# Half-sized openings of two expert stages, and layer 0's attention weights loaded from ScalarE

## The chip, the cores and the metric

One Trainium2 chip, one core of it. The metric is the time of one execution in device microseconds; the kernel before takes 1258.99 us, the median of 3 runs (1258.21 to 1260.54).

## What is computed

Four layers over x of 8 batches, 256 tokens each, 256 channels. `ctx` has the same shape.

```python
x = x + xattn0(layernorm(x), ctx)            # 16 heads of 16, softmax with a mask
x = x + ffn0(layernorm(x))                   # 8 experts, each takes its best 64 tokens of each batch
x = x + xattn1(layernorm(x), ctx)            # as above, with a time decay instead of the mask
x = x + ffn1(layernorm(x))                   # self-attention block, then 8 experts, top 2 per token

# ffn0: top_p, top_idx = top_k(softmax(x @ gate), 64) for each expert and batch
#       y = gelu(x[top_idx] @ w1[e]) @ w2[e] * top_p, added back at top_idx
# ffn1: h = x + self_attention(layernorm(x)); token -> its 2 best experts, at most 512 tokens each
#       y = (relu(buf @ w1[e] + b1[e]) @ w2[e] + b2[e]) * 0.8, weighted by the two gates
```

Each expert has 256 x 1024 and 1024 x 256 weights (1 MB each in float32) and 512 slots in both stages.

## The kernel before

Five engines run five programs that meet at semaphores; each engine takes its instructions in the written order. TensorE (PE) does all products, ScalarE (ACT) reads PSUM banks and does exponentials and Gelu, VectorE (DVE) does maxima, norms and routing, GpSimd (POOL) does reciprocal roots, splits and all gathers and scatters by index, and SyncE (SP) issues nearly all plain loads and stores.

**Attention** (`attention_rounds_0`, `attention_rounds_12`) is a software pipeline over batches: a turn prepares batch n+3 (`lp`: norm), projects batch n+2 (`la`), takes maxima of scores of n+1 (`ls`) and finishes batch n (`lc`), with the output product and the router one turn later (`lo`). Projections are float32; the projected queries and keys are split into bfloat16 parts by ACT and POOL, stored (`parked`) and loaded again as stacked rows (STK), on which scores run.

**The start.** SP issues x of batch 0, the constants `cfs` (identity and small tables), `cbs`, TD and CD, all counted by one semaphore `s_const` (64). Then, in turn -3 of `body`, ctx and mask of batch 0; then `load_attn(0)` (L491 to L496): WQKV (768 KB, key, query and value weights in one transfer), BQK, BV, WO, BO, counted by `s_w[0]` (80); then the other x. PE waits for `s_const`, and in its first projecting turn for `s_w[0]` >= 80, before it turns batch 0's normed rows (L1555), projects keys and then queries (`project`, L1477), then values (L1485). DVE waits for the same count before `quarter_bias`, POOL before `add_output_bias`. The normed rows need a reciprocal root by POOL (L649), which POOL reaches behind its constants (L654 to L660).

**Layer 0's expert stage.** DVE turns the positions of the chosen tokens into one-hot blocks, `mark(e)` (L1292), PE matches them, 16 small products each (L1659), and DVE reads row numbers and probabilities out, `find(e)` (L1299, L1300). The order is mark one ahead of find, for e = 0 to 7. POOL gathers the 512 rows of an expert in four transfers of 128 rows (`inputs_0`, L718), as soon as `v_find` is e + 1. PE waits for all eight finds, then turns expert 0's rows (`turn_inputs`, L1672, 8 transposes), multiplies them by W1 (`hidden`, L1684: 8 column blocks of 2 products with 512 columns, two records each in float32, 32 in all), turns expert 1's rows and goes on: `hidden(e + 1)`, then the four outputs of e (L1699), with the turn of e + 2 before the last of them. ACT copies the turned rows (`turned`, L909 or L911) and applies Gelu (L926) or Relu with a bias (L928). `pieces()` writes this order out, and AT, the count of the piece in it, gives every wait its value. The last two experts of layer 0 are already worked in halves of 256 slots (`halved`), so that attention of the next layer can begin among them.

**The last expert stage.** The router's probabilities become two picks per token (PICK, DVE). PE counts with two products, `tri` (running counts) and ONES (totals), both float32 (L1738, L1739); DVE makes slot numbers from them (L1376 to L1404), one-hot blocks (L1407 to L1416), PE the token of each slot (L1746), POOL gathers by it. Between them DVE also multiplies the probabilities by the picks (`picked(G12)`, L1376 and L1378), which only the gates need; PE's gate products (L1752) come behind `hidden(8)`.

## Time and profile before

| | |
|---|---|
| median of 3 runs | 1258.99 us |
| the profiled execution's own time | 1260.48 us |
| its span in the trace | 1258.2 us |
| PE busy | 1091.7 us (87%) |
| DVE, ACT, POOL busy | 595.6, 415.3, 404.0 us |
| mean granted clock | 0.936 |

The profile page gives busy times over the span, and the span in 40 slices. A slice says how full an engine was, not whether the end waited for it; the chain of waits does. The stretches named below are read from the timeline, where each instruction has its start, its length and, in brackets, how long its engine stood before it and what ended that.

### The profile page before, as it was taken

What the parts mean: (1) busy time and instruction counts of PE and PEld (TensorE: products, weight loads), DVE (VectorE), ACT (ScalarE), POOL (GpSimd) and SP (SyncE); (2) the same over time, 40 slices, a digit from 0 to 9 for tenths busy, and PEclk for the clock granted to TensorE, in tenths of its full rate; (3) what the DMA queues carried; (4) which work ended last, traced back from release to release, by engine and by line L of the source; (5) the groups of instructions that cost most, each with busy time, mean ns of one, the idle gap of its engine ahead of it and who ended that gap; (6) DMA issues with size and microseconds to landing.
All of it is one profiled execution on the core that took longest, in us unless ns stands there. A gap on an engine that the chain in (4) does not pass through costs nothing.

```text
span 1258.2 us, 18559 instructions
## 1 busy us (share of the span) xinstructions
PE 1091.7 (87%) x6616; PEld 734.5 (58%) x6616; DVE 595.6 (47%) x2176; ACT 415.3 (33%) x576; POOL 404.0 (32%) x352
## 2 busy tenths in 40 slices
PE   3699998837999999979999999889887289999995
PEld 3356565424666688846666666556553146666665
DVE  4677876563000000266777766878775701111111
ACT  2254444312222211324443445544543032222220
POOL 4353433005143444322211223323320141344433
PEclk9699999867999999979999999999988589999998
DMA  6734554422144333462343322345362032434421
GB/s 178 194 90 132 139 138 115 147 63 72 58 153 149 125 126 101 121 160 86 110 113 108 78 77 77 102 123 132 93 177 86 30 96 68 142 126 120 135 80 39
DMA packets 94640, 140.29 MB, mean 111 GB/s; under 512 B 17560, under 2 KB 74719, under 8 KB 94548
## 3 DMA queue, kind: packets, MB, share of 16 engines
q1 hardware_dynamic: 85332, 114.52, 31.8%
q0 software_dynamic: 9216, 24.58, 6.3%
q8 instruction: 53, 0.87, 0.3%
q14 instruction: 39, 0.32, 0.1%
HBM read 103.41 MB, written 35.66 MB: 111 GB/s over the span
## 4 chain that ended last, share of the span: by engine, by line
PE 70%; DVE 13%; issue 6%; ACT 4%; DMA 4%; POOL 1%; SPq 1%; POOLq 0%; DVEq 0%; ACTq 0%
PE PTT L1684 18%; PE PS L1699 8%; PE PO L1536 8%; PE PS L1477 6%; PE PTT L1521 5%; DVE JUNK L1175 4%; PE PS L1500 4%; PE PM L1699 4%; PE PO L1699 4%; PE PS L1485 3%; PE PM L1561 3%; ACT XINT L870 2%; PE PTT L1519 2%; PE PTT L1526 2%; DVE MX L1170 2%
## 5 line engine op out<-in xcount | busy, mean ns | idle before, releaser
L1684 PE MATMUL PTT<-YALL,WREG 128*128 128x512 f32 (+1 forms) x576 | 227.9, 555 | 3.7 <-issue 2.9
L870 ACT ACTIVATE XINT<-PTT 128x1024 f32<-128x1024 f32 x192 | 191.4, 1025 | 109.4 <-PE PTT L1521 74.7
L1500 PE MATMUL PS<-STK 96*128 96x256 bf16 x768 | 144.1, 290 | 47.2 <-DVE MX L1175 28.0
L1684 PEld LDWEIGHTS PTT<-YALL,WREG 128*128 128x128 f32 x576 | 111.1, 194 | 112.0 <-issue 108.2
L649 POOL TENSOR_TENSOR RSTD<-VE,POWH 128x2 f32<-128x2 f32 x48 | 34.4, 716 | 392.2 <-DVE VE L1010 391.9
L1521 PE MATMUL PTT<-STK 99*128 99x256 bf16 (+1 forms) x768 | 142.0, 284 | 20.6 <-ACT XINT L870 15.5
L1500 PEld LDWEIGHTS PS<-STK 96*128 96x128 bf16 x768 | 58.6, 101 | 128.7 <-DVE MX L1175 62.4
L1699 PE MATMUL PS<-WREG,STK 128*128 128x256 f32 x512 | 113.0, 379 | 0.0
L1521 PEld LDWEIGHTS PTT<-STK 99*128 99x128 bf16 (+1 forms) x768 | 74.6, 101 | 59.4 <-ACT XINT L870 26.0
L1175 DVE CUSTOM_DVE_ANT_0 JUNK<-PS,XINT 128x256 bf16<-128x256 f32 x256 | 94.2, 418 | 31.2 <-PE PS L1500 29.5
L1699 PEld LDWEIGHTS PS<-WREG,STK 128*128 128x128 f32 x512 | 97.4, 190 | 18.2 <-issue 5.7
L1536 PE MATMUL PO<-XINT,VA 128*32 128x256 f32 x1536 | 107.4, 399 | 0.7 <-DVE YALL L1047 0.7
L1175 DVE CUSTOM_DVE_ANT_0 JUNK<-PS,YALL 128x256 bf16<-128x256 f32 x256 | 93.6, 418 | 19.6 <-issue 14.6
L1170 DVE TENSOR_REDUCE MX<-PS 128x2 f32<-128x512 f32 x128 | 83.2, 672 | 10.8 <-PE PS L1500 10.5
L1047 DVE STREAM_TRANSPOSE YALL<-PO 128x256 f32<-128x256 f32 x96 | 43.1, 449 | 85.8 <-PE PO L1536 84.4
L1317 DVE SCALAR_TENSOR_TENSOR YALL<-PS,PSLOT,YALL 128x256 f32<-128x256 f32 x16 | 7.7, 483 | 152.5 <-PE PS L1699 124.4
L926 ACT ACTIVATE STK<-PTT 128x512 f32<-128x512 f32 (+1 forms) x80 | 40.9, 512 | 106.5 <-PE PTT L1684 106.5
L697 POOL TENSOR_TENSOR XINT<-XINT,QKP 128x1024 f32<-128x1024 f32 x24 | 51.1, 2130 | 71.0 <-ACT QKP L832 51.0
L928 ACT ACTIVATE STK<-PTT,B1S 128x512 f32<-128x512 f32 x64 | 44.0, 687 | 88.9 <-PE PTT L1684 88.9
L1327 DVE TENSOR_TENSOR YALL<-PS,XINT 128x256 f32<-128x256 f32 x16 | 6.8, 425 | 135.4 <-PE PS L1699 135.4
L1536 PEld LDWEIGHTS PO<-XINT,VA 128*32 128x32 f32 x1536 | 41.2, 112 | 39.8 <-issue 20.4
L1526 PE MATMUL PTT<-cbs,TDI 128*128 128x256 bf16 x384 | 63.0, 272 | 0.0
(195 smaller groups left out, 1613.2 us busy)
## 6 DMA issues: line engine op xcount, KB each, us to landing
WREG<-in_w SPq DMA_DIRECT2D x32, 1024.0 KB, 6.2
query_key_parts<-QKP SPq DMA_DIRECT2D x24, 768.0 KB, 3.7
STK<-query_key_parts SPq DMA_DIRECT2D x96, 192.0 KB, 3.5
STK<-query_key_parts SPq DMA_DIRECT2D x96, 128.0 KB, 3.5
STK<-query_key_parts SPq DMA_DIRECT2D x96, 64.0 KB, 3.8
YALL<-in_ctxT SPq DMA_DIRECT2D x16, 256.0 KB, 3.1
WQKV<-in_wqkv SPq DMA_DIRECT2D x3, 768.0 KB, 5.1
Xall<-in_x SPq DMA_DIRECT2D x8, 256.0 KB, 6.7
```

The costliest lines, as they stand in the source:

```text
L697: nc.gpsimd.tensor_tensor(QKFLAT, QKFLAT, QKP[0], ALU.subtract).then_inc(g_split, 1)
L870: nc.scalar.activation(PT[pr % 4].rearrange("p h a t -> p (h a t)"), PTT[pr % 2][:, :, :].rearrange("p h k -> p (h k)"), ACT.Exp).then_inc ...
L928: ins = nc.scalar.activation(dst[:, f, :], src, ACT.Relu, bias=B1S[:, e - NE, f:f + 1])
L1170: ins = nc.vector.tensor_reduce(MX[:, a, 2 * hp:2 * hp + 2], bank, AX.X, ALU.max)
L1175: ins = nc.vector.tensor_tensor_reduce(out=JUNK[:, a, h], in0=bank[:, h, :], in1=BMK[t.next().par][:, 0, a, :] if ls == 0 else DECAY[:, a, :],
L1477: ins = mm(bk[:, mt * T:(mt + 1) * T], WQKV[r][:, w, a, mt * P:(mt + 1) * P], src[:, a, :], start=(a == 0), stop=(a == CT - 1))
L1500: ins = mm(bk[:, h * T:(h + 1) * T], QS[q.par][0:KSTK, 2 * hp + h, a * P:(a + 1) * P], KS[q.par][0:KSTK, 2 * hp + h, :], start=True, stop= ...
L1521: ins = mm(bk[:, a, :], KS[t.par][0:rows, 2 * pr + h, a * P:(a + 1) * P], QS[t.par][0:rows, 2 * pr + h, :], start=(lc == 2 or (lc == 1 and ...
L1526: ins = mm(flat.rearrange("p (x t) -> p x t", t=P)[:, 0:4:3, :], TDI[:, i, :], corr, start=False, stop=True, skip_group_check=True)
L1536: ins = mm(PO[32 * g:32 * g + 32, 0:T], VA[t.par][:, a, 4 * j + g, :], PT[(2 * j + g // 2) % 4][:, g % 2, a, :], start=(a == 0), stop=(a = ...
L1684: ins = mm(PTT[k % 4 // 2][:, k % 2, 0:cols.stop - cols.start], W1[par][:, c, f * P:(f + 1) * P], ZT[par][:, c, cols], start=(c == 0), sto ...
L1699: ins = mm(bk[:, 0:C], src[:, f, at:at + P], W2[par][:, f, :], start=(f == 0), stop=(f == FT - 1))
```

## The change

Three groups of edits, as one diff.

1. *Start.* ACT issues layer 0's attention weights at the very beginning: key weights and BQK (`s_k0`), query weights (`s_q0`), value weights, BV, WO, BO (`s_w[0]`, now 64). SP no longer issues them; it issues ctx of batch 0 third. `cfs` has its own semaphore `s_cf`. PE waits for `s_cf` only, then for each weight where it is used. POOL casts the triangle to bfloat16 (`TRI`) among its constants.
2. *Openings.* Experts 0 and 8 are turned and multiplied in two halves of 256 slots. In layer 0, PE matches experts 0 and 1, does the first half, matches 2 and 3, does the second half, matches 4 to 7 and turns expert 1; DVE marks and finds 0 and 1, then marks 2 to 7, then finds them.
3. *ScalarE tables and routing.* One-element activations (`WARM`) call Exp at the start, Gelu ahead of layer 0's experts, Exp behind them. PICK, ONES and the triangle are bfloat16, the totals are counted first, and `picked(G12)` moves behind the slot numbers.

```diff
-            yield from (("t", 0), ("h", 0), ("t", 1))
+            yield from (("t", 0, 0), ("h", 0, 0), ("t", 0, 1), ("h", 0, 1), ("t", 1))
...
-            sp.dma_start(cfs[:, :], cf).then_inc(s_const, 16)
+            sp.dma_start(cfs[:, :], cf).then_inc(s_cf, 16)
+            sp.dma_start(CTX[0], ctxT[0].rearrange("(a p) t -> p a t", p=P)).then_inc(s_ctx[0], 16)
...
-                    load_attn(0)
...
-            pool.wait_ge(s_const, 64)
+            pool.wait_ge(s_cf, 16)
...
+            nc.gpsimd.tensor_copy(TRI[:, :], tri).then_inc(g_const, 1)
...
-                    pool.wait_ge(s_w[lp], 80)
+                    pool.wait_ge(s_w[lp], 64 if lp == 0 else 80)
...
+            first = wqkv[0].rearrange("w (a p) c -> p w a c", p=P)
+            act.dma_start(WQKV[0][:, 1, :, :], first[:, 1]).then_inc(s_k0, 16)
+            act.dma_start(BQK[0][:, :, :], bqk[0]).then_inc(s_k0, 16)
+            act.dma_start(WQKV[0][:, 0, :, :], first[:, 0]).then_inc(s_q0, 16)
+            act.dma_start(WQKV[0][:, 2, :, :], first[:, 2]).then_inc(s_w[0], 16)
+            act.dma_start(BV[0][:, :], bv[0].partition_broadcast(P)).then_inc(s_w[0], 16)
+            act.dma_start(WO[0][:, :, :], wo[0]).then_inc(s_w[0], 16)
+            act.dma_start(BO[0][:, :], bo[0].partition_broadcast(P)).then_inc(s_w[0], 16)
+            act.wait_ge(s_cf, 16)
+            nc.scalar.activation(WARM[:, :], cst("slot"), ACT.Exp)
...
+            nc.scalar.activation(WARM[:, :], cst("token")[:, 0:1], ACT.Gelu)
...
-            turned(0)
-            hidden(0)
+            for half in range(2):
+                turned(0, half)
+                hidden(0, half)
             turned(1)
...
             hidden(NE - 1, 1)
+            nc.scalar.activation(WARM[:, :], cst("slot"), ACT.Exp)
             attention_rounds_12(act, body)
...
-            mark(0)
-            for e in range(NE):
-                if e + 1 < NE:
-                    mark(e + 1)
+            for e in range(2):
+                mark(e)
+                find(e)
+            for e in range(2, NE):
+                mark(e)
+            for e in range(2, NE):
                 find(e)
...
-            picked(G12[:, :, :], PICK, PRR.unsqueeze(1).to_broadcast([P, 2, NT, NE]))
-            dve.wait_ge(p_rte, 2)
+            dve.wait_ge(p_rte, 1)
             s.step(nc.vector.tensor_copy(TOT, PS[1][:, 0:2 * NE * NT].rearrange("p (k i e) -> p k e i", k=2, i=NT)))
...
+            picked(G12[:, :, :], PICK, PRR.unsqueeze(1).to_broadcast([P, 2, NT, NE]))
             s.step(nc.vector.tensor_scalar(FIT[:, :, :], LS[:, :, :], float(SLOT), None, ALU.is_le))
...
-            pe.wait_ge(s_const, 64)
+            pe.wait_ge(s_cf, 16)
...
+                if isinstance(q.n, int) and q.n == 0:
+                    pe.wait_ge(s_k0 if w == 1 else s_q0, 32 if w == 1 else 16)
...
+            match(0)
+            match(1)
+            turn_inputs(0, 0)
+            hidden(0, 0)
+            match(2)
+            match(3)
+            turn_inputs(0, 1)
+            hidden(0, 1)
+            for e in range(4, NE):
+                match(e)
+            turn_inputs(1)
             pe.wait_ge(v_find, NE)
             pe.wait_ge(v_found, NE)
-            turn_inputs(0)
-            hidden(0)
-            turn_inputs(1)
...
-            mm(PS[0][:, 0:2 * NT * NE], tri, picks, start=True, stop=True).then_inc(p_rte, 1)
+            pe.wait_ge(g_const, 9)
             mm(PS[1][:, 0:2 * NT * NE], ONES[:, :], picks, start=True, stop=True).then_inc(p_rte, 1)
+            mm(PS[0][:, 0:2 * NT * NE], TRI[:, :], picks, start=True, stop=True).then_inc(p_rte, 1)
...
-            turn_inputs(NE)
-            hidden(NE)
+            for half in range(2):
+                turn_inputs(NE, half)
+                hidden(NE, half)
             gates()
```

## Rows read from the trace of the kernel before

**Rows 1.** The page: the chain that ended last, shares of the span by engine.
```profile
PE 70%; DVE 13%; issue 6%; ACT 4%; DMA 4%; POOL 1%; SPq 1%; POOLq 0%; DVEq 0%; ACTq 0%
```

**Rows 2.** Timeline of the start: start us, us, engine, line, tiles, count [idle, releaser].
```profile
6.14 0.45 POOL L654 TENSOR_SCALAR LOWS<-cfs 128x64 f32<-128x64 f32 x2 [5.18 <-DMA YALL<-in_cd]
...
8.29 0.73 DVE L1015 TENSOR_SCALAR XINT<-Xall,MV,RSTD 128x256 f32<-128x256 f32 x2 [3.35 <-POOL RSTD L649]
...
13.75 1.26 POOL L674 TENSOR_TENSOR Xall<-Xall,BO 128x512 f32<-128x512 f32 x1 [5.50 <-DMA BO<-in_bo]
...
13.76 1.09 PE L1555 MATMUL PS<-cfs,XINT 128*128 128x128 f32 x4 [13.76 <-DMA BO<-in_bo]
...
21.97 2.13 POOL L697 TENSOR_TENSOR XINT<-XINT,QKP 128x1024 f32<-128x1024 f32 x1 [4.12 <-ACT QKP L832]
```

**Rows 3.** Windows of the start: stretch, five engines' busy time, granted clock, DMA share, GB/s.
```profile
2.00:6.00 4.00, 0.00 (x0) 0.00 (x0) 2.22 (x8) 0.00 (x0) 0.00 (x0) 1.00 0.83 261
6.00:14.00 8.00, 0.24 (x1) 0.27 (x2) 0.91 (x3) 0.00 (x0) 2.20 (x8) 1.00 0.92 246
```

**Rows 4.** Timeline: the slot search ahead of layer 0's expert stage.
```profile
281.48 2.36 DVE L1292 TENSOR_TENSOR XINT<-cfs,XINT 128x1024 bf16<-128x1024 f32 x2
...
282.85 0.59 PE L1659 MATMUL PS<-XINT 128*64 128x4 bf16 x16 [1.74 <-DVE XINT L1292]
...
286.63 1.01 POOL L718 DMA_INDIRECT YALL<-normed_rows_of_batches,ROWI  x1 [0.30 <-issue]
```

**Rows 5.** Timeline: the opening of layer 0's expert stage.
```profile
293.00 1.94 PE L1672 MATMUL PTT<-cfs,YALL 128*128 128x128 f32 x8 [0.45 <-DVE ROWI L1299]
...
295.71 16.77 PE L1684 MATMUL PTT<-YALL,WREG 128*128 128x512 f32 x32 [0.77 <-ACT YALL L909]
...
314.18 13.97 PE L1684 MATMUL PTT<-YALL,WREG 128*128 128x512 f32 x32 [0.83 <-issue]
```

**Rows 6.** Chain of waits: one half-expert's hidden products in mid-stage (start, us, what).
```profile
456.53 6.91 PE PTT L1684 x32
```

**Rows 7.** Windows: the slices in which the granted clock rises in the two openings.
```profile
301.00:302.00 1.00, 1.00 (x3) 0.49 (x2) 0.00 (x0) 0.00 (x0) 0.89 (x1) 0.83 0.39 115
1018.00:1019.00 1.00, 1.00 (x3) 0.38 (x2) 0.00 (x0) 0.47 (x1) 0.94 (x1) 0.93 0.44 131
```

**Rows 8.** Timeline of ScalarE and PE, end of layer 0's experts, then layer 1's first exponential.
```profile
512.70 0.38 ACT L926 ACTIVATE STK<-PTT 128x256 f32<-128x256 f32 x1 [0.48 <-PE PTT L1684]
513.21 0.58 ACT L851 COPY XINT<-PS 128x512 f32<-128x512 f32 x1
...
514.66 1.89 PE L1477 MATMUL PS<-XINT,WQKV 128*128 128x256 f32 x8
...
561.70 1.28 ACT L870 ACT_TABLE_LOAD   x1
563.00 1.02 ACT L870 ACTIVATE XINT<-PTT 128x1024 f32<-128x1024 f32 x1
...
564.08 0.39 PE L1521 MATMUL PTT<-STK 105*128 105x256 bf16 x2 [0.84 <-ACT XINT L870]
```

**Rows 9.** Timeline: VectorE in the routing of the last layer.
```profile
988.68 0.43 DVE L1376 TENSOR_TENSOR XINT<-XINT 128x256 f32<-128x256 f32 x1
...
989.97 0.42 DVE L1384 COPY XINT<-PS 128x256 f32<-128x256 f32 x1 [0.41 <-PE PS L1739]
```

**Rows 10.** Timeline: the opening of the last expert stage.
```profile
1005.09 1.01 POOL L718 DMA_INDIRECT YALL<-normed_rows,ROWI  x1 [0.31 <-issue]
...
1007.88 0.48 PE L1672 MATMUL PTT<-cfs,YALL 128*128 128x128 f32 x1 [0.71 <-DMA YALL<-normed_rows,ROWI]
...
1013.91 16.07 PE L1684 MATMUL PTT<-YALL,WREG 128*128 128x512 f32 x32 [0.91 <-issue]
...
1029.82 1.52 PE L1752 MATMUL PM<-XINT 128*128 128x96 bf16 x32
...
1033.39 13.97 PE L1684 MATMUL PTT<-YALL,WREG 128*128 128x512 f32 x32 [1.15 <-issue]
```

More of the change, by code:

```diff
@@ L458, in halved, with opening, turned_at @@
             return NE - 2 <= e < NE
-        def turned_at(e):
-            return AT["t", e] + CT
+        def opening(e):
+            return e % NE == 0
+        def turned_at(e, half=1):
+            return (AT["t", e, half] if opening(e) else AT["t", e]) + CT
         def hidden_at(e):
-            return (AT["h", e, 1] if halved(e) else AT["h", e]) + FT
+            return (AT["h", e, 1] if halved(e) or opening(e) else AT["h", e]) + FT
         def out_at(e, st):
@@ L472, in hidden_part @@
         def hidden_part(e, half):
-            return ht[:, e % 2] if half is None else ht[:, half, :, 2 * P * (e % 2):2 * P * (e % 2) + 2 * P]
+            if half is None:
+                return ht[:, e % 2]
+            if opening(e):
+                return ht[:, 0, :, 2 * P * half:2 * P * half + 2 * P]
+            return ht[:, half, :, 2 * P * (e % 2):2 * P * (e % 2) + 2 * P]
         @block.sync
@@ L512, in body @@
                         load_sums(3)
-                if lp is not None and lp < 2:
+                if lp is not None and lp < 2 and not (isinstance(z.n, int) and z.n == 0):
                     held(p_a, 4 * (z.n - 1))
@@ L901, in _, with turned @@
             nc.scalar.copy(part(1), REST).then_inc(a_topk, 1)
-            def turned(e):
+            nc.scalar.activation(WARM[:, :], cst("token")[:, 0:1], ACT.Gelu)
+            def turned(e, half=None):
+                cols = slice(0, SLOT) if half is None else slice(SLOT // 2 * half, SLOT // 2 * half + SLOT // 2)
                 for c in range(CT):
-                    k = AT["t", e] + c
+                    k = AT[("t", e) if half is None else ("t", e, half)] + c
                     act.wait_ge(p_h, k + 1)
-                    src = PTT[k % 4 // 2][:, k % 2, :]
+                    src = PTT[k % 4 // 2][:, k % 2, cols]
                     if e < NE:
-                        ins = nc.scalar.copy(ZT[e % 2][:, c, :], src)
+                        ins = nc.scalar.copy(ZT[e % 2][:, c, cols], src)
                     else:
-                        ins = nc.scalar.activation(ZT[e % 2][:, c, :], src, ACT.Identity,
+                        ins = nc.scalar.activation(ZT[e % 2][:, c, cols], src, ACT.Identity,
                                                    bias=LNP[:, 3, c:c + 1], scale=LNP[:, 2, c:c + 1])
@@ L916, in hidden @@
                 if e >= 2:
-                    act.wait_ge(p_y, out_at(e - 2 if half is None else NE - 4 + half, 3))
-                if e == NE:
+                    act.wait_ge(p_y, out_at(NE - 4 + half if halved(e) and half is not None else e - 2, 3))
+                if e == NE and half == 0:
                     act.wait_ge(s_b1, 16)
@@ L947, in _ @@
             nc.scalar.activation(HID[:, :, 0, :], OHH, ACT.Identity, scale=cst("token")[:, 0:1]).then_inc(a_high, 1)
-            turned(NE)
-            hidden(NE)
+            for half in range(2):
+                turned(NE, half)
+                hidden(NE, half)
             turned(NE + 1)
@@ L1237, in body @@
                     dve.wait_ge(p_a, 4 * q.n + 4)
+                    if first and q.n == 0:
+                        dve.wait_ge(s_w[0], 64)
                     wait(dve, p_pv, QUADS * (q.n - 1))
@@ L1482, in values @@
                 kv = XNT if la == 2 else CTX[q.par]
+                if isinstance(q.n, int) and q.n == 0:
+                    pe.wait_ge(s_w[0], 64)
                 for tk in range(TT):
@@ L1651, in _, with match @@
             pe.wait_ge(g_part, 2 + TT)
-            for e in range(NE):
+            def match(e):
                 pe.wait_ge(v_mark, e + 1)
@@ L1661, in _, with turn_inputs @@
                 ins.then_inc(p_find, 1)
-            def turn_inputs(e):
+            def turn_inputs(e, half=None):
                 par = e % 2
                 for c in range(CT):
-                    k = AT["t", e] + c
+                    k = AT[("t", e) if half is None else ("t", e, half)] + c
                     wait(pe, a_h, k - 3)
-                    for st in range(ST):
+                    for st in range(ST) if half is None else range(2 * half, 2 * half + 2):
                         if c == 0:
@@ L1753, in gates @@
                 ins.then_inc(p_gate, 1)
-            turn_inputs(NE)
-            hidden(NE)
+            for half in range(2):
+                turn_inputs(NE, half)
+                hidden(NE, half)
             gates()
```

37 lines of the change are left out of this document (26 added, 11 removed).

## The prediction

> **What bounds the kernel now.** I read the chain of waits first: PE holds 70% of it [rows 1], so time is won only where PE stands or works at the lower level of its clock, or where every engine waits for one. The timeline shows four such places. At the start PE's first instruction is at 13.76 us, released by BO, the last of layer 0's weights, while the normed rows it needs were ready at 8.29 + 0.73 = 9.02 [rows 2]. Ahead of layer 0's experts PE stands behind the marks and finds of all eight [rows 4, 5]. In the last routing DVE waits for a count [rows 9]. Ahead of the last experts PE waits for 512 gathered rows [rows 10]. Both expert openings run slowly at first: 16.77 and 16.07 us [rows 5, 10], where two halves at full clock take 2 x 6.91 = 13.82 [rows 6]; so they lose 2.95 and 2.25 us. The granted clock goes from 0.50, that is 1.2 GHz, to 1.00, that is 2.4 GHz, at about 301.3 and 1018.1 [rows 7], 5.6 and 4.2 us into the products.
>
> The sum is made against the profiled execution: span 1258.2, own time 1260.48, which is 1.49 above the median of 1258.99.
>
> **Start.** PE now needs `cfs`, the normed rows, then ctx and the key weights. POOL began its constants at 6.14, released by the last of the four constant loads (CD); constants, the root and the norm end at 9.02, 2.88 later [rows 2]. The new cast of the triangle is one more POOL instruction of 128 columns, which I price at 0.45 by the two instructions of 64 columns that take 0.45 [rows 2] (bounds 0.2 and 0.9). PE then starts 2.88 + 0.45 + 0.07 = 3.4 us after `cfs` lands. When does it land? The loads moved 261 GB/s from 2 to 6 us [rows 3]. Ahead of `cfs`' end stand x (256 KB), `cfs` (308 KB) and as much of ACT's key and query weights, 1.13 MB or so: 2 + 1.13/0.26 = 6.3 us; if the two issuers overlap better at the start, 5.1. I take 5.9. PE starts at 9.3 instead of 13.76: -4.5 us (5.1 gives -5.3; 7.9, two us of contention more, gives -2.5).
>
> Does the lead survive? Key and query products start cold as now, and the values behind them, some 6 us after PE's start and so at about 15.5, need BO's load, the seventh of ACT's. All loads through the second batch's x are 2.7 MB: at 246 GB/s [rows 3] they are in by 2 + 11 = 13. POOL has bias addition of 1.26 behind BO [rows 2], the mask conversion and batch 1's root behind that, 4 us in all, and the first split was at 21.97 [rows 2], so it is wanted at 17.5: 13 + 4 = 17 just fits. This is thin cover; BO at 15 would give back 1.5 us. ACT's seven issues and its Exp load end before the turned rows want ACT. The later rounds follow each other by data only, so I keep the 4.5.
>
> Beside that: the Trainium skill, "DMA: Bandwidth & Descriptors", section "Issuing engines are not separate DMA queues", says that transfers from all issuers run on the same 16 DMA engines and interleave, so that spreading them saves issue time only. This speaks against the change as a gain of bandwidth; I count on order alone, and the trace agrees that little bandwidth is free (DMA share 0.92 from 6 to 14 us [rows 3]). It is behind the first rival.
>
> **Layer 0's opening.** Mark 0 alone ends at 281.48 + 1.18, its 16 small products take 0.59 [rows 4], and find 0 comes 0.3 us sooner than now. The second gather starts at 286.63 [rows 4], so now 286.35, and lands 2.8 later, as 1005.09 to 1007.88 in the other stage [rows 10]: 289.1. Two more transposes behind it at the lower level (1.94/8 = 0.24 each [rows 5]), 0.24 for the last of the first column block, ACT's copy of 256 columns at 0.38 [rows 8] and two semaphores: first half at 290.5 instead of 295.71. It takes 6.91 plus half of the time till the clock rises; after 4.2 to 5.6 us, so +2.1 to 2.8 [rows 7], I take 2.4: end 299.8. Then matches 2 and 3, which are now on PE's path: 0.59 each at the lower level, 0.3 if it all halves, I take 0.5, 1.0 in all; the half turn 0.45; the hand-over to ACT and back 0.65 (now 0.83 for the full size [rows 5]): second half at 301.9, end 308.8. Matches 4 to 7 2.0, turn of expert 1 0.87, hand-over 0.83: 312.5 instead of 314.18. That is -1.7; with matches at 0.59 and 2.95 lost to the clock it is -0.6; I take -1.3. DVE's finds 4 to 7, each shorter than a match, lie under the matches and the turn; without that cover they cost about 1.5. The gathers of expert 2, which now wait for find 2 at about 301, stand behind eight gathers and four of sums on POOL at 1.3 each, so till about 301 anyway, and their rows are wanted only some 30 us later. Bounds +0.5 and -2.5.
>
> **ScalarE tables.** The load for Gelu leaves the opening, where ACT stood waiting for slow products anyway: 0. The load for Exp of 1.28 stood between ACT's last query bank and the first exponential (561.70), and PE waited 0.84 for that [rows 8]; it goes: -1.0, between PE's 0.84 and ACT's 1.3. It now follows the last Gelu, at 512.70 + 0.38, and ends with its own activation at 514.6; ACT's copy of the turned rows, which began at 513.21, then ends 0.58 later at 515.2, and the queries, which began at 514.66 [rows 8], start 0.5 late. What queues behind it on ACT are the key and query banks and the first split, for which POOL waits, so +0.5 counts in full. Net -0.5 (bounds +0.5 and -1.3).
>
> The Trainium skill's "ScalarE: Activation LUTs", section "What ACT_TABLE_LOAD costs", gives 1283 ns for the load and about 1380 more for a drain. Here Exp starts at 563.00, 1.30 after the load began [rows 8], so the trace shows no drain. By the page both ends would grow by 1.4: net -0.5 again, about.
>
> **Routing.** DVE's copy of the totals moves from 989.97 to where the second product began, 988.68 [rows 9], if the bfloat16 totals count is done by then. One product and one sum of 0.43 each stand between the picks and that point, so PE has 0.9 us for one product of 256 columns, where PE now does both counts in float32, two records each, by 989.9, 2.1 after the picks: -1.3 (bounds -0.9 and -1.5). The moved product and sum, 0.9 us, delay the gates' blocks, which PE wants only behind the second half, some 15 us later: 0.
>
> **Last opening.** Not counting the 1.3: row block 1 is turned at 1007.88 + 0.48, its second column block 0.5 later, ACT's half bank with scale 0.5 and a semaphore: first half at 1009.6 instead of 1013.91. + 6.91 + 2.4 = 1018.9; half turn 0.45 and hand-over 0.85: 1020.2; + 6.91 = 1027.1; gates 1.4 [rows 10], turn 0.9, hand-over 1.15: 1030.5 instead of 1033.39 [rows 10]. -2.9 (a clock that rises 1.5 us later and a hand-over of 1.2 give -1.8; a rise 1 us sooner with shorter hand-overs -4.0). The fourth gather lands some 3 us behind the second, well under the first half's 9.
>
> Sum: -4.5 - 1.3 - 0.5 - 1.3 - 2.9 = -10.5. 1260.48 - 10.5 = 1249.98 for a run like the profiled one, and 1258.99 - 10.5 = 1248.5 for the median, which I predict.
>
> **Rivals.**
>
> *Transfers bind the start.* ACT's loads share engines with x and `cfs`, as that page says, and `cfs` lands when nearly two thirds of the 2.45 MB of first loads are in, at 2 + 1.6/0.25 = 8.5 us. For it: the DMA share. Against it: `cfs` is second on its queue. PE starts at 11.9, -1.9; total -7.9: 1251.1.
>
> *Halving gains nothing.* The matches stay at 0.59, the clock rises later since the first half starts colder, hand-overs take 1.2: layer 0's opening 0, the last one -1.5, start as forecast: -7.8, 1251.2. For it: 3 us of matches were free under DVE's marks and are no longer. Against it: PE starts its products 5.2 us earlier.
>
> *The start does not reach the end.* The lead is taken back before scores of batch 0, by POOL behind BO or by the parked parts: -6.0, 1253.0. Against it: nothing in that stretch has a fixed time once the loads are in.
>
> *Slower.* PE stands between the halves, and the clock falls back or never rises in either: each opening then loses 13.8 instead of 2.4, 11.4 more, twice 22.8; with the rest, +12.3: 1271.3. It decides from 10.5 us of extra loss, 21 us of products at the lower level more than forecast. Against it: the first half alone holds PE for 9 us without a pause, and the clock rose after 5.6 and 4.2; and gaps of 0.83 and 1.15 between stages let it not fall.
>
> **How the numbers follow.** Forecast 0.58; transfers 0.14, halving 0.12, no lead 0.07, slower 0.03, and 0.06 for a mixture that comes out within 0.2% or above. Faster by over 0.2% (2.5 us, about what a measurement of this kernel can tell from no change): 0.92; within 0.04; slower 0.04. The forecast's own terms add up to -5.2 to -14.6 at their ends, all at once; for 8 in 10 I take 1245.0 to 1253.2, which holds the first three rivals.
>
> **What would show it.** PE's first transpose at 8.5 to 10, released by DVE or `cfs`; first scores near 33 instead of 37.5; the first half's products 5 us ahead of the present start relative to mark 0, of 9.3 us, and expert 1's products 314.18 - 281.48 - 1.3 = 31.4 us after mark 0 begins; no table load in front of the first exponential of layer 1; the copy of totals 0.9 us after the last pick; the last stage's second expert 2.9 us nearer to the end of the token search. Wrong would be PE's first instruction behind 12, the clock at 0.50 in a second half, or an end above 1253.2.

## The result and the profile after

The changed kernel took 1244.22 us (median of 4 runs, 1242.43 to 1244.95) against 1258.60 (4 runs, 1258.07 to 1260.54): ratio 0.9889, 95% interval 0.9865 to 0.9912, that is -14.0 us (-17.0 to -11.1). Forecast was -10.5, so 1248.5, with 1245.0 as the low end, 0.8 above what was measured. Two later measurements gave 0.9911 (0.9879 to 0.9942) and 0.9891 (0.9866 to 0.9916); over all three, 15 runs of the changed kernel have a median of 1244.95 and 75 of the kernel before 1258.66: -13.7. The direction held; a quarter of the measured gain was not in the forecast.

The profiled executions differ by 15.1 us of span (1258.2 to 1243.1). The page's chain by engine is as in [rows 1] (PE 70%, DVE 12% in place of 13%): shares don't show 1%. What does is the difference between the starts of the same instruction in the two timelines:

| stretch | after minus before at its end | its part | forecast |
|---|---|---|---|
| start, to the first rounds' end (239 us) | -3.9 | -3.9 | -4.5 |
| last round of layer 0's attention (247) | -6.0 | -2.1 | none |
| layer 0's opening, to expert 1 (314) | -7.3 | -1.3 | -1.3 |
| layer 1's opening behind the Exp load (517) | -6.7 | +0.6 | +0.5 |
| scatter and gather of expert 6 (531) | -8.8 | -2.1 | none |
| first round of layer 1's attention (557) | -9.7 | -0.9 | none |
| first exponential of layer 1 (581) | -11.0 | -1.2 | -1.0 |
| last routing (994) | -12.2 | -1.3 | -1.3 |
| last opening, to expert 9 (1033) | -15.3 | -3.1 | -2.9 |

The start, in the timeline of the changed kernel (start us, us, engine, line, tiles, count, [idle, releaser]), against [rows 2]:

```profile
5.86 0.45 POOL L667 TENSOR_SCALAR LOWS<-cfs 128x64 f32<-128x64 f32 x2 [4.90 <-DMA cfs<-in_cf]
...
9.08 1.08 PE L1603 MATMUL PS<-cfs,XINT 128*128 128x128 f32 x4 [9.08 <-DVE XINT L1052]
...
14.14 1.26 POOL L688 TENSOR_TENSOR Xall<-Xall,BO 128x512 f32<-128x512 f32 x1 [5.93 <-DMA BO<-in_bo]
...
18.23 2.12 POOL L711 TENSOR_TENSOR XINT<-XINT,QKP 128x1024 f32<-128x1024 f32 x1
```

`cfs` lands at 5.9 and PE starts at 9.08, as forecast (5.9 and 9.3). But the last of the weights, BO, is in at 14.14, where 13 was counted, and the first split at 18.23, where 17.5 was wanted: a lead of 4.68 at PE's start is 3.74 there.

Layer 0's opening in the timeline, against [rows 4, 5]:

```profile
285.18 9.75 PE L1733 MATMUL PTT<-YALL,WREG 128*128 128x256 f32 x32 [0.55 <-ACT YALL L939]
...
295.14 0.40 PE L1708 MATMUL PM<-XINT 128*64 128x4 bf16 x16
...
296.69 7.14 PE L1733 MATMUL PTT<-YALL,WREG 128*128 128x256 f32 x32 [0.56 <-issue]
...
306.89 2.38 PE L1733 MATMUL PTT<-YALL,WREG 128*128 128x512 f32 x5 [0.92 <-ACT YALL L939]
```

The first half takes 9.75 (forecast 9.3), the second 7.14, so it runs at full clock; matches cost 0.40 each and partly overlap. From mark 0 (275.48) to expert 1 it is 31.4 us, as forecast. Windows of the rise of the clock (stretch, busy time of PE, PEld, DVE, ACT and POOL, granted clock, DMA share, GB/s), against [rows 7]:

```profile
290.00:291.00 1.00, 1.00 (x5) 0.85 (x4) 0.00 (x0) 0.35 (x1) 0.70 (x2) 0.77 0.18 70
1000.00:1001.00 1.00, 1.00 (x5) 0.84 (x4) 0.00 (x0) 0.13 (x1) 0.92 (x1) 0.78 0.48 123
```

It rises 5.3 and 3.1 us into the products (before 5.6 and 4.2), but under half-size work. The last opening, against [rows 10]:

```profile
997.34 8.67 PE L1733 MATMUL PTT<-YALL,WREG 128*128 128x256 f32 x32 [0.73 <-issue]
...
1007.53 7.14 PE L1733 MATMUL PTT<-YALL,WREG 128*128 128x256 f32 x32 [1.09 <-issue]
...
1018.08 2.38 PE L1733 MATMUL PTT<-YALL,WREG 128*128 128x512 f32 x5 [1.15 <-issue]
```

ScalarE around its Exp load, against [rows 8], in the timeline:

```profile
505.81 1.28 ACT L973 ACT_TABLE_LOAD   x1
507.10 0.20 ACT L973 ACTIVATE WARM<-cfs 128x1 f32<-128x1 f32 x1
507.21 0.57 ACT L879 COPY XINT<-PS 128x512 f32<-128x512 f32 x1
...
507.92 1.97 PE L1521 MATMUL PS<-XINT,WQKV 128*128 128x256 f32 x8 [0.39 <-ACT XINT L879]
...
552.05 1.02 ACT L898 ACTIVATE XINT<-PTT 128x1024 f32<-128x1024 f32 x1 [0.26 <-PE PTT L1572]
```

The queries wait 0.39 for the late copy; the first exponential at 552.05 has no load ahead of it. The load and its own activation hold ACT for 1.40, as long as the load of 1.28 and a one-element activation take. The Trainium skill's "ScalarE: Activation LUTs", section "What ACT_TABLE_LOAD costs", adds a drain of about 1380 ns to the load; this trace shows none.

Now the terms that the forecast had not. The -0.9 at 557 us is a shorter stretch at the low clock (1.4 us less lost to it, as defined below). The larger ones: the first is a level of the clock. Kernel before, timeline of PE, end of layer 0's attention; then its window from 239 to 247 us:

```profile
241.45 0.61 PE L1519 MATMUL PTT<-YALL,cbs 128*128 128x512 bf16 x1 [2.01 <-DMA STK<-NMT]
241.85 0.64 PE L1521 MATMUL PTT<-STK 99*128 99x256 bf16 x2
```

```profile
239.00:247.00 8.00, 5.99 (x24) 3.01 (x23) 2.59 (x8) 2.26 (x3) 0.69 (x1) 0.57 0.37 106
```

The same place in the changed kernel, and its window:

```profile
237.79 0.38 PE L1567 MATMUL PTT<-STK 99*128 99x256 bf16 x2 [2.22 <-DMA STK<-NMT]
238.01 0.38 PE L1565 MATMUL PTT<-YALL,cbs 128*128 128x512 bf16 x1
```

```profile
238.00:246.00 8.00, 7.71 (x71) 4.23 (x70) 1.18 (x3) 5.73 (x7) 0.47 (x1) 1.00 0.72 242
```

Behind a wait of about 2 us the clock is at 1.2 GHz in the one and at 2.4 GHz in the other, though the wait is longer in the other.

The second is the gather that waits for expert 6's scattered sums. Before, then after, in POOL's timeline:

```profile
526.72 0.98 POOL L724 DMA_INDIRECT sums_of_batches<-YALL,ROWI  x1 [0.30 <-issue]
531.30 1.04 POOL L718 DMA_INDIRECT YALL<-sums_of_batches,ROWI  x1 [3.60 <-DMA sums_of_batches<-YALL,ROWI]
```

```profile
520.06 0.98 POOL L738 DMA_INDIRECT sums_of_batches<-YALL,ROWI  x1 [0.30 <-issue]
522.54 1.05 POOL L732 DMA_INDIRECT YALL<-sums_of_batches,ROWI  x1 [1.50 <-DMA sums_of_batches<-YALL,ROWI]
```

3.60 against 1.50 us for the same transfer.

### The profile page after: what moved, and what is told of

Same layout as the page of the kernel before. It is cut to its first block, busy times and chain, and to the rows that moved or that the text cites. A ratio compares the mean times of both kernels' runs of the same rounds, so it can differ in the third digit from the quotient of the medians.

```text
span 1243.1 us, 18698 instructions
## 1 busy us (share of the span) xinstructions
PE 1083.8 (87%) x6656; PEld 743.4 (60%) x6678; DVE 595.5 (48%) x2176; ACT 420.1 (34%) x599; POOL 408.2 (33%) x353
## 3 DMA queue, kind: packets, MB, share of 16 engines
q1 hardware_dynamic: 83972, 113.21, 31.9%
## 4 chain that ended last, share of the span: by engine, by line
PE 70%; DVE 12%; issue 6%; ACT 4%; DMA 4%; POOL 1%; ACTq 0%; SPq 0%; POOLq 0%; DVEq 0%
PE PTT L1733 18%; PE PS L1748 8%; PE PO L1582 8%; PE PS L1521 6%; PE PTT L1567 5%; DVE JUNK L1212 4%; PE PS L1546 4%; PE PM L1748 4%; PE PO L1748 4%; PE PS L1531 3%; PE PM L1609 3%; ACT XINT L898 2%; PE PTT L1572 2%; DVE MX L1207 2%; PE PTT L1565 2%
## 5 line engine op out<-in xcount | busy, mean ns | idle before, releaser
L1733 PEld LDWEIGHTS PTT<-YALL,WREG 128*128 128x128 f32 x640 | 124.0, 195 | 100.8 <-issue 92.7
L1567 PE MATMUL PTT<-STK 99*128 99x256 bf16 (+1 forms) x768 | 140.1, 281 | 26.3 <-ACT XINT L898 15.1
L1207 DVE TENSOR_REDUCE MX<-PS 128x2 f32<-128x512 f32 x128 | 83.2, 672 | 10.6 <-PE PS L1546 10.3
L956 ACT ACTIVATE STK<-PTT 128x256 f32<-128x256 f32 (+1 forms) x88 | 42.3, 481 | 107.0 <-PE PTT L1733 107.0
L958 ACT ACTIVATE STK<-PTT,B1S 128x512 f32<-128x512 f32 (+1 forms) x72 | 46.1, 640 | 87.0 <-PE PTT L1733 87.0
```

The lines of the kernel that those rows point to most:

```text
L958: ins = nc.scalar.activation(dst[:, f, :], src, ACT.Relu, bias=B1S[:, e - NE, f:f + 1])
L1207: ins = nc.vector.tensor_reduce(MX[:, a, 2 * hp:2 * hp + 2], bank, AX.X, ALU.max)
L1567: ins = mm(bk[:, a, :], KS[t.par][0:rows, 2 * pr + h, a * P:(a + 1) * P], QS[t.par][0:rows, 2 * pr + h, :], start=(lc == 2 or (lc == 1 and ...
L1733: ins = mm(PTT[k % 4 // 2][:, k % 2, 0:cols.stop - cols.start], W1[par][:, c, f * P:(f + 1) * P], ZT[par][:, c, cols], start=(c == 0), sto ...
```

## The experiments

Each group of runs had its own runs of the kernel before: medians 1258.27, 1259.05, 1258.66 and 1258.83 (15 to 20 runs each, 1250.87 to 1262.52 in all). "Lost to the clock" below is the sum over slices of 1 us of (1 - granted clock) times PE's busy time.

**1. Both kernels again (`b_again`, `a_again`).** No edit.

> The kernel before, run once more with a profile. The comparison of the two profiles leaves two gains that no edit names: 2.1 us around 239 to 247 us, where TensorE ran 5 us at 1.2 GHz behind a wait of 2.0 us for a row load, and 2.7 us around 525 to 552 us, where the scatters of experts' rows landed 5.1 us after their start instead of 2.4. Theory A (chance of the run, not the change): this profile shows at least one of the two stretches as in the changed kernel, so the span is 1 to 4 us shorter than 1258.2. Theory B (this program always has them at these places, and the shift of the start moved it out of them): both stretches as before, span 1258 within 0.7.

> The changed kernel once more. Theory A: one of the two stretches, or both, appears in its slow form in this profile (span up to 1247) or in some of its runs, and the times scatter over 3 us or more. Theory B: both in the fast form, 1243 to 1245 us, 14.3 us below the kernel before.

The kernel before: 1255.41, span 1253.2. Its trace has the fall at 238 to 247 us (2.5 us lost to the clock; 2.7 in the first) and the late landing (3.37 us). The changed kernel: 1247.73 (5 runs), ratio 0.9911 (0.9879 to 0.9942); no fall, a wait of 1.51. Over these two pairs neither difference looked like an accident; the third profile of the changed kernel (7, `a_third`) has the fall again. What else varies by run is short falls of the clock from 760 to 975 us: 11.5 us lost in the first trace of before, 8.1 in the second, and over all traces from 4.9 to 14.2. They go a long way to the scatter of some 9 us.

How much one pair of profiles is worth shows when the same stretches are measured in more of them: five profiles of the kernel before (two as it is, three with empty instructions in it, see 6) and three of the changed kernel (us; the last columns are the difference of the means and the forecast).

| stretch | before, 5 profiles | changed, 3 profiles | difference | forecast |
|---|---|---|---|---|
| start to POOL's first split | 20.69 to 22.68 | 18.23, 19.08, 18.93 | -3.1 | -4.5 |
| to mark 0, over all of layer 0's attention | 258.9 to 259.7 | 257.3, 257.8, 262.0 | -0.2 | none |
| to expert 1's products | 32.7 to 32.9 | 31.4, 31.4, 31.4 | -1.4 | -1.3 |
| to expert 6's second scatter | 212.5 to 212.8 | 213.2, 213.2, 213.2 | +0.6 | +0.5 |
| to the gather behind it | 2.5 once, else 4.4 to 4.6 | 2.5, 2.5, 2.5 | -1.6 | none |
| to layer 1's first exponential | 30.0 to 31.8 | 29.5, 29.4, 29.6 | -1.4 | -1.0 |
| to the last token search's products | 432.5 to 437.8 | 434.1, 434.9, 430.9 | -1.8 | -1.3 |
| from their end to expert 9's products | 30.6 to 31.1 | 28.0, 29.2, 29.5 | -1.9 | -2.9 |
| to the end | 224.8 to 225.1 | 225.0, 225.9, 225.3 | +0.5 | none |

The sum is -10.4, against -15.1 in the first pair and -13.7 between the medians of all timed runs. That this comes near the forecast is no proof of it: the start and the last opening gave less than forecast, the landing gave 1.6 that the forecast had not, and with so few profiles of kernels that scatter by 9 us the 3.3 us between -10.4 and -13.7 can't be placed in a stretch.

**2. Start alone (`s_start`), openings alone (`o_open`).** Of the diff ahead of the prediction the first group, without the bfloat16 triangle, or the second. A few lines of each:

```diff
+            act.dma_start(WQKV[0][:, 1, :, :], first[:, 1]).then_inc(s_k0, 16)
+            act.dma_start(BQK[0][:, :, :], bqk[0]).then_inc(s_k0, 16)
...
-            pe.wait_ge(s_const, 64)
+            pe.wait_ge(s_cf, 16)
```

```diff
-            turn_inputs(NE)
-            hidden(NE)
+            for half in range(2):
+                turn_inputs(NE, half)
+                hidden(NE, half)
...
```

> The kernel before with the start alone changed (ScalarE issues layer 0's weights, own counts for the tables, the key and the query weights; no table loads by hand, no bf16 triangle). My sum had -4.5 us; the two profiles show 3.75 to 4.25 at the start: 1254.7. Theory A: -3.9 and chance, 1253.5 to 1256. Theory B (the lead in time moves the program out of the two slow stretches): -3.9 - 2.1 and perhaps - 2.7, so 1250 to 1252.6.

> The kernel before with the half-sized openings of experts 0 and 8 and the new order of marks, finds and matches alone. By the sum -1.3 - 2.9 = -4.2, by the profiles -1.3 - 3.1 = -4.4: 1254.3. Theory A: the stretch at 239 to 247 us, which lies ahead of every edit of this kernel, is slow or fast as chance has it. Theory B: it is slow as in the kernel before, since nothing ahead of it has changed. If the openings hold more than the profiles say (4.4), as a third way, the time is under 1252.5.

Start alone: 1251.30 (10 runs), ratio 0.9951 (0.9932 to 0.9970), -6.2 us (-8.6 to -3.8). Openings alone: 1249.85 (10 runs), 0.9934 (0.9915 to 0.9953), -8.3 (-10.7 to -5.9). The forecast's -4.5 for the start lies within; its -4.2 for both openings does not. The trace of the start alone has the fall and a wait of 3.39 for the landing; that of the openings alone has neither (1.48). -4.2 and the landing's -2.1 are -6.3, within the interval. But that trace, whose own time of 1250.08 is near the median, also says that not all of the -8.3 comes from the openings: mark 0, ahead of which nothing of this edit runs, begins at 277.94 us in it and at 279.55 to 281.85 in the five profiles of the table in 1. Against their means it has -1.0 at the start, -2.2 from there to mark 0 (no fall of the clock), -1.4 and -2.0 in the two openings and -1.6 at the landing. Whether the first two come by chance of the execution or by the changed program is open.

**3. Tables and routing alone (`wr`).**

```diff
+            nc.scalar.activation(WARM[:, :], cst("slot"), ACT.Exp)
...
-            picked(G12[:, :, :], PICK, PRR.unsqueeze(1).to_broadcast([P, 2, NT, NE]))
...
+            picked(G12[:, :, :], PICK, PRR.unsqueeze(1).to_broadcast([P, 2, NT, NE]))
...
-            mm(PS[0][:, 0:2 * NT * NE], tri, picks, start=True, stop=True).then_inc(p_rte, 1)
...
+            mm(PS[0][:, 0:2 * NT * NE], TRI[:, :], picks, start=True, stop=True).then_inc(p_rte, 1)
...
```

> The kernel before with two parts of the change alone: the exponential's table loaded ahead of layer 1's rounds, and the routing's edits. By my terms -0.5 and -1.3 us, so 1.8 us below the kernel before; in the profile the first exponential at 581 us has no table load ahead (-1.2 us), layer 1's opening queries wait for ScalarE (+0.6 us), and the last opening's first half starts 1.3 us sooner against its last round. Rival: that the whole effect of the change outside start and openings is nothing, 1258 to 1259 us. What the two together have beyond 3 us would be a term that none of mine has.

1259.88 (10 runs), ratio 1.0011 (0.9996 to 1.0027), -0.5 to +3.4 us. The steps stand in the trace at their forecast size: against before, the start of a layer-1 round goes from +0.91 to -0.48 us over the first exponentials, and the routing from +0.72 to -0.58. The time shows nothing of the -1.8, and the interval shuts it out. That trace was 2.1 us behind the kernel before at 240 us already, 1.3 of it behind a longer fall of the clock at 215 to 223, so there the clock took what the two parts gave. A part is in the last opening, too. Before, then in `wr`, in POOL's timeline, with PE's first products behind it (before: 1013.91 [rows 10]):

```profile
1006.40 1.15 POOL L718 DMA_INDIRECT YALL<-normed_rows,ROWI  x1 [0.30 <-issue]
```

```profile
1005.82 2.04 POOL L721 DMA_INDIRECT YALL<-normed_rows,ROWI  x1 [0.31 <-issue]
...
1014.19 15.88 PE L1690 MATMUL PTT<-YALL,WREG 128*128 128x512 f32 x32 [0.92 <-issue]
```

The third gather of expert 8's rows takes 0.9 us longer beside DVE's gate blocks (1005.76 to 1009.26 there), as only the fourth does in the kernel before (1.97, the blocks at 1005.45 to 1008.95). It is one that the first products wait for: they need all four gathers where the opening is whole, and start 12.47 us behind the search's last product in place of 11.61: of the 1.3 of the routing 0.4 is left. With the opening in halves the first products need two gathers only and start 7.3 us behind the search, with the routing's edits or without (7.22 to 7.28 in the changed kernel's three profiles, 7.22 in `o_open`). What remains of the difference between -1.8 and the measured time stays open. The three parts alone add up to -6.2 - 8.3 + 1.4 = -13.1, near the whole, but each of them is uncertain by about 2 us.

**4. Is BO's landing what the start lost? (`x_hold`).**

```diff
...
+                    sp.dma_start(CTX[1], ctxT[1].rearrange("(a p) t -> p a t", p=P)).then_inc(s_ctx[1], 16)
+                    held(s_w[0], 64)
                     for i in range(2, NB):
...
```

> The changed kernel with x of batches 2 to 7 issued by SyncE only when layer 0's weights have all landed, and ctx of batch 1 ahead of them. Theory E: BO landed at 14.1 us instead of my 13 because six loads of x, issued from 5.6 us on, share the DMA engines with it, and GpSimd's queue behind BO held the first split back by 0.6 us; here BO lands at 10 to 12 us, the first split follows the cast at once (about 17.6 instead of 18.2) and the start is 0.6 us shorter. Rival: the slow query products (clock at 1.2 GHz till 15.4) set the split, BO is no matter: split at 18.0 or later. If x comes too late for batch 2's norm (wanted at 27), the end is later instead.

1246.15 (6 runs), 0.9908 (0.9880 to 0.9936). Its timeline:

```profile
12.87 1.26 POOL L690 TENSOR_TENSOR Xall<-Xall,BO 128x512 f32<-128x512 f32 x1 [4.66 <-DMA BO<-in_bo]
...
13.37 2.75 PE L1523 MATMUL PS<-XINT,WQKV 128*128 128x256 f32 x8
...
18.15 2.13 POOL L713 TENSOR_TENSOR XINT<-XINT,QKP 128x1024 f32<-128x1024 f32 x1 [1.19 <-ACT QKP L859]
```

BO comes 1.27 us sooner than in the first profile of the changed kernel, where the forecast had it (13), and the split 0.08 sooner: the queries take 2.75 (2.20 there), and the split now waits for ACT's cast behind them. But the length of the queries goes by the moment at which the clock rises, which is 15.1 us in this profile, 14.0 in that one, and anything from 12.3 to 15.2 in the others of the changed kernel and its variants. The profile to compare with is `a_again`, where it rises at 15.2:

```profile
13.38 2.78 PE L1521 MATMUL PS<-XINT,WQKV 128*128 128x256 f32 x8
...
15.01 1.26 POOL L688 TENSOR_TENSOR Xall<-Xall,BO 128x512 f32<-128x512 f32 x1 [6.80 <-DMA BO<-in_bo]
...
19.08 2.12 POOL L711 TENSOR_TENSOR XINT<-XINT,QKP 128x1024 f32<-128x1024 f32 x1
```

Beside queries as slow, the split is 0.93 sooner in `x_hold`. In all three profiles of the changed kernel the split comes 4.1 us behind BO, which lands at 14.14, 15.01 and 14.86. So BO's landing is what the start lost, 0.7 to 1.6 us of it, and slow queries stand close behind as a second bound. The time is no shorter than the changed kernel's by more than the scatter.

**5. The table load behind ScalarE's turns (`l_late`).**

```diff
-            nc.scalar.activation(WARM[:, :], cst("slot"), ACT.Exp)
-            attention_rounds_12(act, body)
+            def body_12(t, *layers):
+                body(t, *layers)
+                if t.n == NB - 2:
+                    nc.scalar.activation(WARM[:, :], cst("slot"), ACT.Exp)
+            attention_rounds_12(act, body_12)
```

> The changed kernel with the one-element Exp, which loads the table, not directly behind the last Gelu but behind ScalarE's first projecting turn of layer 1, where it waits 3.9 us for TensorE. By the profiles the load in its first place holds back the copy of the turned rows and costs 0.4 to 0.6 us, so the queries begin 0.39 us sooner behind the keys (no wait of TensorE there) and the time is 0.5 us shorter than the changed kernel's; if the lost half microsecond is hidden by GpSimd's queue, no difference at all.

In the trace the keys start at 508.20 and the queries at 509.93:

```profile
508.20 1.89 PE L1526 MATMUL PS<-YALL,WQKV 128*128 128x256 f32 x8
509.93 1.89 PE L1526 MATMUL PS<-XINT,WQKV 128*128 128x256 f32 x8
```

1.73 behind, where it is 507.92 - 505.64 = 2.28 in the changed kernel: the 0.55 is the load. The time, 1245.68 (4 runs), 0.9903 (0.9871 to 0.9935), can't tell 0.55 us.

**6. What makes the landing late? (`n_pe40`, `n_pool40`, `a_pe118`, `n_pe40b`).** In the slow landings a packet of a queue that brings instructions starts 1.1 to 1.8 us behind the second scatter (528.5 in before), in the fast ones it lies 3.7 to 10.5 us ahead of it (509.8 after). Empty instructions should move it: 40 on PE in the kernel before (`n_pe40`, and the same program again as `n_pe40b`), 40 on POOL (`n_pool40`), and 118 on PE in the changed kernel (`a_pe118`).

```diff
+            for _ in range(40):
+                pe.nop(nofuse=True)
```

> The kernel before with 40 empty instructions in TensorE's program ahead of its first wait, where it stands idle for 13.7 us anyway; nothing else. In three traces (the kernel before twice, the start alone) the two scatters of expert 6's last rows land 4.9 to 5.1 us after issue with an instruction load of queue q8 right behind them; in three others (the changed kernel twice, the openings alone) they land in 2.4 us and that load is 10 us earlier. Theory C: the load brings TensorE's program, and its place follows the count of TensorE's instructions; then the load comes some us earlier here, the landing is about 2.4 us and the span 2 us shorter. Theory D: the load belongs to another engine: place and landing as before, 4.9 to 5.1.

> The kernel before with 40 empty instructions in GpSimd's program ahead of its first wait for data. Theory C (TensorE's program): scatters land 4.9 to 5.1 us after issue, as before. Theory D (GpSimd waits for its own program): the load moves and they land in 2.4 us.

> The changed kernel with 118 empty instructions on TensorE at its start, before the wait for the constants. Forty of them in the kernel before moved the packet of TensorE's instructions from 1.8 us behind expert 6's second scatter to 3.7 us ahead of it, and the next gather waited 1.49 us in place of 3.60. Theory that a packet of TensorE's code between the scatters and the gather is what makes them land late: in the changed kernel the packet at 544.4 comes some 118*54/40 = 160 instructions sooner, near 521.5, behind the second scatter at 520, and the gather, which waits 1.50 us, waits 3.3 to 3.6 us; where the packet misses that place by more than 1.5 us, the gather waits 1.5 us. Rival, that 3.60 against 1.50 us hangs on something else (the phase of the rows' descriptors, the run): the gather waits 1.5 us although the packet lies there. The 118 instructions themselves cost nothing before 4.5 us, as TensorE starts at 9.1 us.

> The kernel before with 40 empty instructions on TensorE at its start, again. In its first profile the packet of code lay off the scatters and the gather came 2.1 us sooner; its time did not show it (ratio 1.0009, 0.9990 to 1.0027). Theory that the late landing is in the timed executions of the kernel before as well: ratio 0.998, that is 2 us less. Rival, that in the timed executions the landing is not late or other falls of the clock outweigh it: ratio 1.000 again.

It looked settled at first. With 40 on PE the packet was at 522.7 and the gather waited 1.49; with 40 on POOL it was at 528.4 and the gather waited 3.53. Then the 118 on PE moved the packet nowhere (10.5 us ahead of the second scatter, 10.3 without them), and the same program with 40 on PE, profiled again, had it behind the scatter. POOL's timelines of the two profiles of one program:

```profile
528.86 1.04 POOL L718 DMA_INDIRECT YALL<-sums_of_batches,ROWI  x1 [1.49 <-DMA sums_of_batches<-YALL,ROWI]
```

```profile
531.54 1.04 POOL L718 DMA_INDIRECT YALL<-sums_of_batches,ROWI  x1 [3.37 <-DMA sums_of_batches<-YALL,ROWI]
```

Times: 1.0009 (0.9990 to 1.0027) and 0.9999 (0.9979 to 1.0018), 8 and 12 runs of the 40 on PE; one run each of the others, 1257.98 with 40 on POOL and 1253.0 for `a_pe118`. The latter is 8 us above the changed kernel's first profile, and as much more is lost to the clock over its whole span, 46.9 us against 38.9. My theory of a packet that the code's length places falls. What stands is an association: in 18 profiled executions of all kernels the wait is 3.4 to 3.6 us in the six where the packet lies just behind the scatter, and 1.5 in the twelve others. By kernel: late in six of eight without the openings' edits, in none of ten with them. Whether the packet delays the landing, or something delays both, is open.

**7. PE kept busy in the wait (`f_before`, `f_after`, `f_again`, `fl`).** Eight products into a free bank, overwritten by the next one; `fl` has the late table load of 5 too.

```diff
                 if lc is not None:
+                    if lc == 0 and la is None and ls is None:
+                        pe.wait_ge(g_mask, 2 * (t.n + 1))
+                        wait(pe, a_exp, 8 * t.n - 1)
+                        for _ in range(8):
+                            mm(PTT[0][:, 0, :]..., identb, BMK[t.par][:, 1], ...)
                     pe.wait_ge(s_nml[t.par], 16 * (t.m + 1))
```

> The kernel before with eight products of the identity and the masks into the free score bank in layer 0's last round, while TensorE waits about 2.0 us for the reordered maxima; their result is overwritten. Theory that the 1.2 GHz from 239 to 247 us (2.1 us dearer than at 2.4 GHz) follows that wait: the products fill 1.8 us of it, the shifted scores behind it take 0.38 us each, not 0.61 to 0.64, and everything after 247 us comes 2 us sooner; time 0 to 2 us under the kernel before. Rival, that the clock there answers to the run and not to the wait: 1.2 GHz in this stretch or no gain. The 16 instructions also move TensorE's packet of code to about 526.7 us, beside the scatters: the gather may wait anything from 1.5 to 3.6 us.

> The changed kernel with the same eight products in the wait of about 2.2 us at 236 us. Theory: the stretch from 236 to 247 us runs at 2.4 GHz in the profiled execution, as it did in two of four of the changed kernel and its variants; the median comes 0 to 2 us below the changed kernel's (1244.2 and 1247.7 us). Rival, that the clock answers to the run: 1.2 GHz there in spite of the products, or no gain.

> The changed kernel with eight overwritten products in layer 0's last wait for the maxima, again. Theory that they keep the clock at 2.4 GHz there: no fall from 236 to 247 us, and the median 0.5 to 2 us under the changed kernel's of this call, by how many of its executions have the fall. Rival: the same median within 0.5 us, since the changed kernel has no fall there in most executions.

> The same with the exponential's table loaded after ScalarE's turns of layer 1's opening, not between them. There the queries then start 0.6 us sooner behind the keys, as in the profile of the variant that has this alone. Expected 0.6 us under the kernel with the eight products, 1243 us; rival: no difference, if the 0.6 us is made up for by the next wait.

In the kernel before: 1253.96 (10 runs), ratio 0.9968 (0.9949 to 0.9987), -4.0 us (-6.4 to -1.6). PE's timeline there, then the window:

```profile
241.17 1.89 PE L1586 MATMUL PTT<-YALL,cbs 128*128 128x512 bf16 x8
243.37 0.39 PE L1519 MATMUL PTT<-YALL,cbs 128*128 128x512 bf16 x1 [0.31 <-DMA STK<-NMT]
243.59 0.38 PE L1521 MATMUL PTT<-STK 99*128 99x256 bf16 x2
```

```profile
239.00:247.00 8.00, 6.52 (x36) 3.59 (x37) 3.99 (x14) 2.32 (x3) 0.69 (x1) 1.00 0.13 43
```

The wait is filled and the clock stays at 2.4 GHz. Empty instructions in the program do not do this: the three profiles with 40 of them have the fall. Over all profiled executions: without the products the fall at 236 to 248 us is there in 11 of 14 (1.3 to 3.2 us lost), with them in 0 of 4. For the kernel before, which has it in every profile without them, the shorter time agrees. Of the seven without the openings' edits all have it; of the six with start and openings four do (the changed kernel itself in one of three profiles), and the openings alone do not. So the change does not undo the fall; the first pair of traces had it on one side, and at most it has become rarer. The landing in this trace was quick too (1.49), and its short falls were the fewest of all (4.9 us lost), so the -4.0 is more than the products' own 2.1.

In the changed kernel nothing comes of it: 1243.48 (4 runs), 0.9885 (0.9861 to 0.9910), then 1246.05 (6 runs), 0.9908 (0.9890 to 0.9926), and `fl` 1246.04 (6 runs), 0.9901 (0.9879 to 0.9924), beside the changed kernel itself, measured with the last two:

> The changed kernel once more, beside its variants of this call. From the two earlier measurements (ratios 0.9889 and 0.9911): 0.990, 1246 us. In the profile the fall of the clock at 238 to 247 us is there or not (it was not in two profiled executions); the gather behind expert 6's second scatter waits 1.5 us, since TensorE's packet of code lies 10 us ahead of that scatter.

1245.34 (6 runs, 1239.82 to 1248.98), 0.9891 (0.9866 to 0.9916). No version measured is better than the change as it stands, by more than its own scatter.

## Right and wrong, step by step

- **Start, -4.5: -3.9 in the first pair, -3.1 over more profiles.** `cfs` at 5.9 and PE at 9.1 held. The step "by 2 + 11 = 13" failed by 1.1 us there, by 2.0 and 1.9 in the two later profiles of the changed kernel: from 6 to 14 us the changed kernel moved 242 GB/s, no more than before [rows 3], and loads that ACT issues early share that. Batch 1's x, issued 2.4 us sooner, is used at 15.70, 0.8 later than before. The Trainium skill's "DMA: Bandwidth & Descriptors", section "Issuing engines are not separate DMA queues", says that transfers of all issuers share the same 16 engines; these two numbers agree with it. "This is thin cover" was the right worry, and "BO at 15 would give back 1.5 us" is what `a_again` shows. `x_hold` shows a second bound close behind that the forecast did not name: slow queries and ACT's cast.
- **Layer 0's opening, -1.3: -1.3.** Its parts missed and made up for each other: POOL's second gather took 1.56 beside DVE's marks, so the first half began 0.7 late and took 0.45 more; matches at 0.40 with overlap gave that back. The gain hangs on the clock: three profiles of openings not halved (`s_start`, `wr`, `f_before`) took 31.3, 31.9 and 32.1 us from mark 0, with an earlier rise (2.8 us into the products in `s_start`, 5.6 in the kernel before), where the others took 32.7 to 32.9.
- **Tables, -0.5: +0.6 and -1.2.** Both ends near what was worked out; `l_late` confirms the +0.6 in its trace by moving the load alone.
- **Routing, -1.3: -1.3. Last opening, -2.9: -3.1 in the first pair, -1.9 over more profiles.** The clock rises 3.1 us into the products in the first profile of the changed kernel, and the first half takes 8.67 us (forecast 9.3); in the two others it rises after 5.7 and 6.1 us, and the half takes 9.95 and 10.17. That this term met its number in the first pair was luck.
- **The failed step is the sum's frame.** The sum was made against one execution as if all outside the five places were fixed ("the later rounds follow each other by data only"), and so put at nothing what lies outside them. In the first pair two stretches outside gave 2.1 us each. *The landing* behind expert 6's scatters is quick in all ten profiles with the openings' edits and late in six of eight without; at 2.1 us that is 1.6 on average, the largest named part of the missing 3.5 us. It goes with the edits, but no run could turn it on or off by itself, so its cause is open. *The fall of the clock* at 238 to 247 us is in all seven profiles without the openings' edits and without the eight products, and in four of six of the changed kernel and its variants, so it gives some 0.7 us. The timed openings alone, -8.3 against -4.2 forecast, have room for both, and their trace shows both. The rest, 1 us or more, no stretch shows; and since start and last opening gave less in the further profiles than in the first, more than that is open (see 1).
- **Rivals.** Transfers did not bind PE's start, halving gained, the lead reached layer 0's later rounds less 0.6 in the first pair and less 1.4 over more profiles, the clock never fell back between halves (second halves of 7.14 us).
- The range's low end was set by the terms' own uncertainty, not by that of the frame. (Their smallest values add up to -2.5 + 0.5 + 0.5 - 0.9 - 1.8 = -4.2, not -5.2 as the prediction says; the largest are -14.6.) The scatter of 9 us of the kernel before, which three runs within 2.3 us had hidden, belonged in it.

## What to carry to other kernels

Add to a sum of terms one for what the profiled execution holds by accident: look through the granted clock in slices, count the short falls behind waits, and ask for each whether the median has it. A term read from one pair of profiles can be wrong by 1 to 2 us here, both for the terms that met their forecast and for those that did not. When a start is brought forward, put the landing of every load behind it against the bandwidth that was already full, and name the second bound as well as the first. A cause found by moving code needs the same program profiled twice: one repeat undid a mechanism that two controls had seemed to prove.

## What the hardware showed that I had not expected

- The same program has the clock at 1.2 GHz behind a wait of some 2 us (239 to 247 us) in some executions and not in others; with eight throw-away products in the wait it was in none of four profiles, without them in 11 of 14.
- The gather behind expert 6's scatters started 2.5 us or 4.3 to 4.6 us after the second of them, nothing between, with a packet of instructions right behind the scatter in every slow case.
- Executions of one kernel spread over 9 us (1253.13 to 1262.52 in 20 runs), with 4.9 to 14.2 us lost to short falls of the clock from 760 to 975 us, over all kernels.
